# Graph network in four layers: paired projections and one count per tile in the first, a flag from TensorE, and a second layer begun by parts

### What does this kernel compute?

```python
# layer 0
h = relu(layernorm(x))
deg = adj.sum(axis=1, keepdims=True) + 1.0
x = x + concat([h, adj @ (h @ neigh_W.T) / deg]) @ lin_W.T
# layer 1
h = relu(layernorm(x))
filt = tanh(adj * adj) * (adj > 0)
vals, idx = top_k(filt, 700)              # per row; nothing is dropped where a row
new_adj = scatter(vals, idx)              # has at most 700 entries above zero
h2 = tanh(h @ W_proj + b_proj)
x = x + relu(new_adj @ (h2 @ W_gcn) + b_gcn)
```

### What was edited?

- In the first layer two tiles share one projection: their transposed rows lie side by side, and `dense_a` runs once for each pair with 256 columns (the last two tiles alone). tanh, its cuts and the copy out also take a pair. `dense_b` still runs per tile, both in the odd tile.
- VectorE adds the mask of the second half to that of the first, so the counts take 13 matmuls for a tile. They are issued for the next tile, after the second half's high products and the transposes and ahead of the second half's low products.
- VectorE cuts the second half's low part in the tile that uses it, after the sums of the tile before, and no longer in the tile before that.
- The flag is formed from counts over 700, marked under tile 24 and summed by a TensorE matmul within tile 25; GpSimd's reduction over the partitions is gone.
- The seven low cuts of GpSimd are VectorE's.
- The second layer's first tile runs as `first_tile`, with high x high, high x low and low x high products issued as parts, each block as its cut arrives.
- The projections' buffers lie on memory that is otherwise used at other times.

```diff
@@ ScalarE, first layer
             def dense_2(p, k):
                 if p == LAYER0:
-                    act.wait_ge(dense_done, k.t + 1)
-                    nc.scalar.activation(HN[:, k.t, :], pd[:, F:2 * F], ACT.Copy).then_inc(dense_kept, 1)
+                    if k.before(T - 2):
+                        act.wait_ge(dense_done, 2 * k.u + 2)
+                        nc.scalar.activation(pair_rows(k.u), pgcn[:, :], ACT.Copy).then_inc(dense_kept, 2)
...
                     if old:
-                        dense_1(p, k.prev())
+                        if p != LAYER0:
+                            dense_1(p, k.prev())
+                        elif k.s == 0:
+                            dense_1(p, Tile(k.u - 1, 0))
@@ VectorE, masks
-                    dve.wait_ge(nz_used, n + 1)
-                    nc.vector.tensor_scalar(NZ[:, q, :], raw_of(p, k, q), 0.0, None, ALU.is_gt).then_inc(nz_ready, 1)
+                    if q == 0:
+                        if beyond(k.t):
+                            dve.wait_ge(nz_ready, n)
+                        nc.vector.tensor_scalar(NZ[:, 0, :], raw_of(p, k, 0), 0.0, None, ALU.is_gt).then_inc(nz_ready, 1)
+                        return
+                    dve.wait_ge(nz_ready, n)
+                    dve.wait_ge(nz_used, k.t + 1)
+                    nc.vector.scalar_tensor_tensor(out=NZ[:, 1, :], in0=raw_of(p, k, 1), scalar=0.0, in1=NZ[:, 0, :],
+                                                   op0=ALU.is_gt, op1=ALU.add).then_inc(nz_ready, 1)
@@ VectorE, the flag
+            def flagged():
+
+                dve.wait_ge(over_summed, 1)
+                nc.vector.tensor_reduce(CALL[0:1, :], pflag[0:1, 0:T], AX.X, ALU.max).then_inc(call_done, 1)
+                dve.wait_ge(call_done, 1)
+                nc.vector.tensor_scalar(FLAG[0:1, :], CALL[0:1, :], 0.0, None, ALU.is_gt).then_inc(flag_done, 1)
...
-                dve.wait_ge(cnt_kept, T)
-                nc.vector.tensor_reduce(CMAX[:, :], CNT[:, :], AX.X, ALU.max).then_inc(cmax_done, 1)
-                dve.wait_ge(call_done, 1)
-                nc.vector.tensor_scalar(FLAG[:, :], CALL[:, :], float(TOP), None, ALU.is_gt).then_inc(flag_done, 1)
@@ VectorE, one tile
                     if old:
                         sums(p, k.prev())
-                    if p == LAYER2 or ((p in L3 or p == LAYER1) and old):
+                    if p == LAYER2 or old:
                         lo(p, k, 1)
+                    counted(p, k)
                     if new:
                         squared(p, k.next(), 1)
                         positive(p, k.next(), 0)
-                    if new and early:
-                        lo(p, k.next(), 0)
                     if old:
                         scaled(p, k.prev())
                     if new:
-                        if not early:
-                            lo(p, k.next(), 0)
+                        lo(p, k.next(), 0)
                         node(p, k.next())
                         positive(p, k.next(), 1)
                     if old:
                         turned(p, k.prev())
                     if k.before(T - 2):
                         squared(p, k.next().next(), 0)
-                    if new and early:
-                        lo(p, k.next(), 1)
+                    if p == LAYER0 and isinstance(k.t, int) and k.t == T - 2:
+                        counted(p, LAST)
+                        dve.wait_ge(cnt_kept, T)
+                        nc.vector.tensor_scalar(OVER[:, :], CNT[:, :], float(TOP), None, ALU.is_gt).then_inc(
+                            over_ready, 1)
+                        lo(p, LAST, 1)
                     if old:
-                        dense(p, k.prev())
+                        if p != LAYER0:
+                            dense(p, k.prev())
+                        elif k.s == 0:
+                            dense(p, Tile(k.u - 1, 0))
...
-                    counted(p, k)
@@ TensorE, counts and projections
-                    for q in range(2):
-                        pe.wait_ge(nz_ready, 2 * k.t + q + 1)
-                        for j in range(HB):
-                            mm = nc.tensor.matmul(pcnt[k.s][:, 0:2], NZ[:, q, j * P:(j + 1) * P], ONEB[:, :],
-                                                  start=q == 0 and j == 0, stop=q == 1 and j == HB - 1)
-                        mm.then_inc(nz_used, 1)
+                    if beyond(k.t - 1):
+                        pe.wait_ge(cnt_kept, k.t - 1)
+                    pe.wait_ge(nz_ready, 2 * k.t + 2)
+                    for j in range(HB):
+                        mm = nc.tensor.matmul(pcnt[k.s][:, 0:2], NZ[:, 1, j * P:(j + 1) * P], ONEB[:, :],
+                                              start=j == 0, stop=j == HB - 1)
+                    mm.then_inc(nz_used, 1)
...
+                if p == LAYER0:
+                    e, s = projections(k), slots(k)
+                    pe.wait_ge(htlo_ready, 2 * k.u + s.stop)
+                    pe.wait_ge(w_lo, cuts_of[p])
+                    for b in range(C):
+                        mm = cut_product(proj_of(b, s), lambda l, a: w[l][:, a, b * P:(b + 1) * P],
+                                         lambda r, a: htp[r][:, a, s, :])
+                    mm.then_inc(proj_done, 1)
+                    return
@@ TensorE, the second layer's first tile
+                    k = Tile(0, 0)
+                    high_high(0, 0, HB)
+                    part(LAYER1, k, 0, True)
+                    dense_b(LAYER0, LAST.prev())
+                    high_low(0, 0, HB)
+                    turn(LAYER0, LAST)
+                    high_high(1, 0, HB - 2)
+                    dense_a(LAYER0, LAST)
+                    part(LAYER1, k, 1, True, blocks=(0, HB - 2))
+                    high_low(1, 0, HB - 2)
+                    bias_row(LAYER1, k)
+                    dense_b(LAYER0, LAST)
+                    high_high(1, HB - 2, HB)
+                    high_low(1, HB - 2, HB)
+                    part(LAYER1, k, 1, True, blocks=(HB - 2, HB))
@@ TensorE, one tile
+                    if p == LAYER0 and k.before(T - 1):
+                        count(p, k.next())
                     part(p, k, 1, True)
                     if into_layer1:
                         general()
-                        turn(p, k.prev())
                         dense_a(p, k.prev())
-                    elif beyond(k.t):
+                    elif p == LAYER0 and k.s == 0 and beyond(k.u):
+                        dense_a(p, Tile(k.u - 1, 0))
+                    elif p != LAYER0 and beyond(k.t):
                         dense_a(p, k.prev())
```

More of the change, by code:

```diff
@@ L147, in build @@
         WHI = sb("WHI", [P, C, 2 * F], F32R)
+        wone_at = -(-nc.sbuf_base // 32) * 32
         WONE = sb("WONE", [P, C, F])
@@ L151, in build @@
         BIAS = sb("BIAS", [P, F])
+        gain_at = -(-nc.sbuf_base // 32) * 32
         GAIN = sb("GAIN", [P, F])
@@ L155, in build @@
         NB = sb("NB", [P, F])
+        cross_at = -(-nc.sbuf_base // 32) * 32
         CROSS = sb("CROSS", [P, F])
@@ L158, in build @@
         SUM2 = sb("SUM2", [P, F])
-        CMAX = sb("CMAX", [P, 1])
+        pair_at = early_at + 4 * (C * 2 * F)
+        H2P = at("H2P", [P, C, 2, P], F32, cross_at)
+        H2HIP = at("H2HIP", [P, C, 2, P], F32R, pair_at)
+        H2LOP = at("H2LOP", [P, C, 2, P], F32R, wone_at)
+        HTLOP = at("HTLOP", [P, C, 2, P], F32R, gain_at)
+        OVER = sb("OVER", [P, T], BF16)
         CALL = sb("CALL", [P, 1])
@@ L169, in build @@
         ROW = sb("ROW", [P, F])
+        hthi_at = -(-nc.sbuf_base // 32) * 32
         HTHI = sb("HTHI", [P, F], F32R)
         HTLO = sb("HTLO", [P, F], F32R)
+        HTHIP = at("HTHIP", [P, C, 2, P], F32R, hthi_at)
         NODE = sb("NODE", [P, T, K])
@@ L201, in build @@
         pnode = bank[6]
+        pflag = bank[7]
+        pgcn = bank[6]
         pturn = bank[4:6]
@@ L230, in build @@
         pick_set, brow_hi, brow_ready = sem("pick_set"), sem("brow_hi"), sem("brow_ready")
-        cmax_done, call_done, flag_done, bits_set = sem("cmax_done"), sem("call_done"), sem("flag_done"), sem("bits_set")
+        over_ready, over_summed, call_done, flag_done, bits_set = (
+            sem("over_ready"), sem("over_summed"), sem("call_done"), sem("flag_done"), sem("bits_set"))
         frow_in, fsq_done, fval_done, fbit_done, fkeep_done, fturned, fout_ready, fout_done, frow_again = (
@@ L283, in ein_bank, with proj_of, pair_rows @@
             return pein[(s * T + t) % 4]
+        def proj_of(a, w):
+            return pd[:, a * F + w.start * P:a * F + w.stop * P]
+        def pair_rows(u):
+            if isinstance(u, int):
+                return HN[:, 2 * u:2 * u + 2, :]
+            return HN[:, bass.ds(2 * u, 2), :]
         def cuts_before(p):
@@ L289, in build, with projections, slots @@
         FIRST_CUTS = 5
+        PAIRS = T // 2 - 1
+        def projections(k):
```

(143 more changed lines are left out.)

2 lines of the change are left out of this document (removed).

### Where does the old version spend its time?

One profiled execution on the slowest core, in us unless ns is written; L12 is line 12 of the kernel. 1 busy time (PEld: TensorE's weight loads), 2 busy tenths in 40 slices (PEclk: granted clock), 3 DMA queues, 4 the chain that ended last, 5 costly groups with the idle time before them and its releaser, 6 DMA issues.

```text
span 2343.0 us, 43419 instructions
## 1 busy us (share of the span) xinstructions
PE 2284.3 (97%) x14308; PEld 2018.3 (86%) x14308; DVE 1667.1 (71%) x3244; ACT 870.3 (37%) x1169; POOL 413.6 (18%) x526
## 2 busy tenths in 40 slices
PE   7999998999999999999999999989999899999998
PEld 5999998999998888888888888878888788878887
DVE  6766666888876666666667656577777777778777
ACT  5444444777750000000013444454444444443333
POOL 5011101443420000000000212112221122212222
PEclk9999998999999999999999999999999999999999
DMA  3444442455520000000102454535554455536663
GB/s 134 143 143 131 145 134 86 161 162 173 164 68 10 19 18 10 18 11 17 68 0 98 150 174 147 173 129 175 170 165 160 146 171 162 173 131 208 201 201 123
DMA packets 55421, 285.38 MB, mean 122 GB/s; under 512 B 6416, under 2 KB 13104, under 8 KB 55216
## 3 DMA queue, kind: packets, MB, share of 16 engines
q1 hardware_dynamic: 48944, 278.62, 36.1%
q10 hardware_dynamic: 6400, 5.90, 0.8%
HBM read 281.08 MB, written 3.41 MB: 121 GB/s over the span
## 4 chain that ended last, share of the span: by engine, by line
PE 93%; DVE 3%; issue 1%; DMA 1%; ACT 1%; POOL 1%; ACTq 0%; SPq 0%; DVEq 0%; POOLq 0%
PE bank L1257 31%; PE bank L1289 26%; PE bank L1296 20%; PE bank L1284 7%; PE bank L1285 7%; PE bank L1334 1%; DVE H L953 1%; PE bank L1315 1%; DVE LO L837 1%; PE bank L1495 0%; DMA SHIFT<-in_be 0%; DMA X<-in_x 0%; POOL H L452 0%; POOL VE L463 0%; ACT HI L508 0%
## 5 line engine op out<-in xcount | busy, mean ns | idle before, releaser
L1289 PE MATMUL bank<-H,HI 128*128 128x512 f32 x2704 | 678.0, 400 | 16.8 <-DVE H L953 11.3
L1289 PEld LDWEIGHTS bank<-H,HI 128*128 128x128 f32 x2704 | 498.6, 190 | 125.9 <-issue 16.0
L1296 PE MATMUL bank<-H,LO 128*128 128x256 f32 (+1 forms) x4056 | 544.8, 284 | 0.8 <-DVE LO L837 0.8
L1296 PEld LDWEIGHTS bank<-H,LO 128*128 128x128 f32 x4056 | 513.8, 189 | 14.7 <-DVE LO L837 1.8
L1257 PE MATMUL bank<-EHI,H 128*128 128x512 f32 x1664 | 521.8, 394 | 0.3 <-DVE ELO L1114 0.3
L463 POOL TENSOR_TENSOR VE<-MV,EPSC 128x1 f32 (+1 forms) x156 | 153.0, 981 | 1857.2 <-DVE MV L881 1857.2
L1124 DVE SCALAR_TENSOR_TENSOR ACC<-bank,NODE,ACC 128x256 f32<-128x256 f32 x806 | 352.1, 479 | 179.9 <-PE bank L1257 168.1
L1257 PEld LDWEIGHTS bank<-EHI,H 128*128 128x128 f32 x1664 | 312.8, 188 | 74.4 <-DVE ACC L1124 0.7
L1284 PE MATMUL bank<-H,HI 128*128 128x258 f32 (+1 forms) x1352 | 337.4, 289 | 7.4 <-DVE H L957 2.8
L508 ACT ACTIVATE HI<-RAW 128x1664 fp32r<-128x1664 f32 x156 | 248.6, 1594 | 253.9 <-PE bank L1289 167.0
L1285 PE MATMUL bank<-H,HI 128*128 128x256 f32 x1352 | 329.8, 284 | 0.0
(11 more groups left out here) (154 smaller groups left out, 2330.8 us busy)
## 6 DMA issues: line engine op xcount, KB each, us to landing
RAW<-in_adjb SPq DMA_DIRECT2D x156, 832.0 KB, 4.5
RAWX<-in_adjb SPq DMA_DIRECT2D x52, 832.0 KB, 4.5
RAWY<-in_adjb SPq DMA_DIRECT2D x52, 832.0 KB, 4.5
RAWZ<-in_adjb SPq DMA_DIRECT2D x52, 832.0 KB, 4.5
EW<-in_e_w SPq DMA_DIRECT2D x16, 512.0 KB, 3.5
out<-X ACTq DMA_DIRECT2D x26, 128.0 KB, 1.8
X<-in_x SPq DMA_DIRECT2D x1, 2560.0 KB, 13.4
X<-in_x SPq DMA_DIRECT2D x1, 768.0 KB, 7.8
```

The source lines that it names most:

```text
L1289: mm = nc.tensor.matmul(pacc[s][:, :], lhs, both, start=begin, stop=end and j == HB - 1)
L1296: mm = nc.tensor.matmul(pacc[s][:, 0:w], LO[:, q, j * P:(j + 1) * P], H[:, q * HB + j, 0:w], start=False, stop=False, skip_group_check=True)
```

### How fast was the old version?

| what | value |
|---|---|
| time, median of 3 runs | 2346.57 us (2345.97 to 2347.82) |
| time of the profiled execution | 2345.11 us |
| span of the profiled execution | 2343.0 us |
| TensorE (PE) busy | 2284.3 us, 97% of the span |
| VectorE (DVE) busy | 1667.1 us, 71% |
| ScalarE (ACT) busy | 870.3 us, 37% |
| GpSimd (POOL) busy | 413.6 us, 18% |
| middle of the first layer, 179.22 to 364.12 us: TensorE busy, granted clock | 184.90 of 184.90 us, 1.00 |
| same stretch: VectorE busy | 122.35 us |
| into the second layer, 379.07 to 423.25 us: TensorE busy, granted clock | 32.34 of 44.18 us, 0.77 |

### What did the forecast say?

The prediction took TensorE to bound the first layer; about 21 us of saved work would mostly go to VectorE stalls and the transition would gain 11 us, giving 2334 us, between 2314 and 2344 us (2313 without stalls).

### Did it help?

The kernel needs nearly the same time, 0.25% more.

The changed kernel takes 2351.78 us (median of 11 runs, 2348.58 to 2356.45); the kernel before took 2346.57 us beside it. The ratio is 1.0025, with a 95% interval of 1.0018 to 1.0033: a little slower. The profiled execution took 2350.3 us, its span is 2348.5 us.

The account below looks back on a forecast made before the run.

Parts of the forecast that it names:

- TensorE sets the pace in the first layer: Middle of the first layer: the chain of waits is TensorE alone, 12.33 us a tile, 24.66 us a pair.
- The saving of work: First layer: halved counts save 0.33 us a tile; with the paired projection about 1.75 us a pair, 21 us over 12 pairs.
- That is about 2 us of stall a pair, so the steady state is about even: First layer's pairs: TensorE waits at the counts for VectorE's second mask, 8.7 against 8.0 us, in odd tiles 12.3 against 11.1.
- The transition gains: Tile 24's end to the second layer's second tile: about 35 us instead of 45.7, 11 less, 1 or 2 more if clock holds.
- The slower side: First layer's odd tiles: each stalls 1.5 us more than reckoned, 12 x 1.5 us, time about 2352 us; chance of slower 0.09.
- A slow GpSimd: First layer, named only with the experiments: GpSimd's slow small operations delay ScalarE's row, for which the transposes wait; no chance given.

### Why was the prediction wrong?

The main cause of the measured outcome, 2351.78 us where 2334 was forecast, is the place of the counts. In order, TensorE takes the next tile's counts before the second half's low products, and they wait for a mask that is the last of VectorE's long chain after the previous tile's end: sums, low half, first mask, low half, two-input mask. With the counts alone put back behind the first half's low products the kernel took 2322.06 us instead of 2351.78, 1.0% below the kernel before.

- That TensorE sets the pace in the first layer, with nothing idle, was right for the kernel before; the change ended it. In the pair of tiles looked at, TensorE stood 0.52 + 0.40 us in the even and 0.74 + 0.54 us in the odd tile, each time first for ScalarE's row and then for the mask.
- The saving of work, 0.33 us a tile for counts and about 1 us a pair for the projection, was right as work: the paired projection takes 1.44 us for two tiles instead of 2 x 1.29. With the counts put back, a pair took 23.9 us against 24.66.
- The step that failed is "That is about 2 us of stall a pair, so the steady state is about even". The mechanism was right: TensorE comes to the counts before VectorE's second mask is done, in both tiles. The two-input mask took 1.88 us, as taken from a like operation (1.02 before). The size was wrong. Counted from the previous tile's end, the even tile's mask was to be done after 8.7 us and TensorE at the counts after 8.0; it was 9.2 and 7.9. Of the 9.2 us, 0.31 is the time until VectorE starts its sums, which the prediction put at nothing. In the odd tile 12.3 against 11.1 us became 12.4 against 10.8. So the stall, taken from start to start, was 1.30 + 1.66 = 2.96 us a pair instead of 1.9 (the profile shows 2.20 of it as idle time), and with 1.95 us of work saved a pair came to 25.67 us, 1.01 us above before, instead of even. Eleven pairs make 11.1 us more than before.
- The wait for ScalarE's row, which the prediction does not name, is part of this stall and adds nothing to it by this trace: VectorE's chain to the mask does not wait for it, and the mask is ready last (0.05 us before the counts start).
- The prediction left out the layer's first two tiles. In the first tile TensorE reached tile 1's counts when VectorE had only just cut the weights' low part (75.50 us) and had a mask, a low cut and the second mask still to do (to 80.10 us); it stood 4.3 us, and its granted clock was 0.51 for the next 6.4 us, which is the 1.2 GHz level. By tile 1's end 7.17 us are lost, of which tile 2 takes back 0.80. Stretches at a lower granted clock (0.74, 0.76 and 0.79 over 6.5 to 8 us) go with another 3.1 us in three of the eleven pairs.
- "The transition gains", 11 us less from tile 24's end to the second layer's second tile and 1 or 2 more if the clock holds, came true: 33.0 us instead of 45.7, 12.7 less. That tile's first products gained another 2.2 us (3.13 us instead of 5.37), as the granted clock was 1.00 over the transition where it had been 0.81, so that the whole gave 14.97 us. What the early flag, the cuts on VectorE and the early sums are worth each was not tried.
- Added up, 14.2 us in the pairs and 6.4 us in the first tiles, both put at nothing, less the 2.2 us, are the 17.8 us between forecast and result, nearly.
- The slower side was named at 2352 us, with odd tiles as its place. That its size came true is luck: it was to come from 1.5 us more stall in each odd tile, and the odd tile stalled 0.5 us and the even one 0.6 us more than reckoned, the rest being the first tiles and the lower clock. Moving only the pair's low cut behind the sums, which shortens the odd tile's chain, brought a pair to 24.00 us and the kernel to 2331.29 us; the even tile's stall and the first tile's were still there.
- A slow GpSimd was the strongest rival, and is not the cause. Its power took 2.62 us and its product 1.63 beside VectorE's cuts and masks. With the counts put back alone (2322.06 us) they took 2.62 and 1.64 us still in every second tile, and the slowdown was gone. Making VectorE wait for them brought 0.55 and 0.19 us, but the kernel then took 2403.49 us, since the wait lengthens the chain that TensorE waits for. With the counts put back as well it took 2332.32 us, because the projection then waits 1.56 us for a low cut that VectorE makes after its mask.

What stays open: how the 29.7 us that the counts' place is worth divide between the stall itself and the lower clock. With the counts put back both were gone: no such wait in the middle of the layer, and a granted clock of 1.00 from 76 to 364 us. By an estimate from these rows the lower clock is some 6 us of it, 3.1 us in the three pairs and about as much in the 6.4 us at 0.51; no run separates the two.

### What carries over to other kernels?

TensorE took its matmuls in order here, so a cheap operation that waits, placed ahead of dear ones that do not, charges its wait to all of them: 13 small matmuls of 0.33 us cost more than their halving saved. Before work is brought forward, follow its input's producer from the moment at which it really starts (here 0.31 us after the consumer went on), in the first iteration as well as in the steady state. Count a stall from start to start: the idle time of the profile showed 2.20 of 2.96 us. When a stall is taken away, look for the next wait in the chain before adding another one: waiting for GpSimd made GpSimd over four times as fast and the kernel slower.

### What did the runs show of the hardware?

GpSimd's operations on 128 x 1 elements depended on what VectorE did beside them. The power took 2.62 us and the product 1.63 us while VectorE cut low halves out of two fp32 operands in on-chip memory and formed its first mask, and 0.55 and 0.19 us while VectorE waited. The Trainium skill, GPSIMD Engine Reference, "8. Key points", says that the two engines share their interfaces to that memory and contend when VectorE works in a 2-port perf mode or has two inputs there; the trace agrees for two inputs, with these numbers. A mask with one input held GpSimd too: in the kernel before, a product beside it took 0.98 us instead of 0.19 and ended with it, at 219.19 and 219.15 us. Which mode that mask ran in, the trace does not show.

```profile
218.12 1.03 DVE L822 TENSOR_SCALAR NZ<-RAWX 128x1664 bf16<-128x1664 f32 x1 [0.88 <-PE bank L1315]
218.21 0.98 POOL L477 TENSOR_TENSOR NMR<-NM,RSTD  x1 [0.17 <-POOL RSTD L472]
```

The mask over 1664 columns took 1.02 us with one fp32 input and 1.88 us once a second input was added to it. The Trainium skill, VectorE: DVE Perf Modes, "The perf-mode tier table", has copies and `tensor_scalar` at twice the rate of `tensor_tensor` for fp32; the trace agrees (a ratio of 1.84), though the slower operation here is a `scalar_tensor_tensor`, which that table does not list.

TensorE's granted clock fell to 0.51 after it had stood for 4.3 us, and it was 0.88 over a stretch of 160 us in which it stood some 2.5 us ahead of each tile's counts (VectorE waiting for GpSimd). With one wait of 1.56 us in a pair (the counts put back as well) it was 1.00 from 180 to 340 us, and in the changed kernel, with waits of 0.4 to 0.7 us, twice in a tile, 1.00 from 180 to 364 us. But behind the same two waits, of 0.74 and 0.54 us, it fell to 0.74, 0.76 and 0.79 in three other tiles of the changed kernel, so here the length of a wait alone does not say whether it falls.
